# A 192-channel mixing block: products cut in 128 and 64 channel rows instead of 96 and 96

## The diff under test

The 192 channels are taken as 128 and 64. One pass of an output uses all 128 rows of TensorE, the second only 64. The transposed inputs lie so that channels 0 to 127 are on all partitions of one half of the tile, and channels 64 to 191 on all partitions of the other. An output with an even number takes 0 to 127 and then the last 64 channels from partitions 64 to 127; an output with an odd number takes 64 to 191, and then the first 64 channels from partitions 0 to 63. The full passes of several outputs stand together, and after them their 64-row passes. K, V and R become one run of passes for all three, and their semaphore counts follow at its end, one after the other. The attention output is ordered in the same way. The weights are loaded by more and smaller transfers, and the transposes have 128 columns for 96.

```diff
-        wkvr = low(HC, [2, 3 * C]).rearrange("p c (w n) -> p c w n", w=3)
+        wkvr = low(P, [5, C])
-        wkf = sb("wkf", [HC, 2, HID])
+        wkf = sb("wkf", [P, HID + HID // 2])
...
+        def rest(odd):
+
+            return slice(0, 64) if odd else slice(64, P)
...
+                def split(dst, src, ready):
+
+                    def columns(odd):
+                        return src.rearrange("p c (k e n) -> p c k e n", e=2, n=P)[:, :, :, odd, :]
+                    load(wide(dst, 0)[0:HC], columns(0)[:, 0], ready)
+                    load(wide(dst, 0)[HC:P], columns(0)[0:P - HC, 1], ready)
+                    load(wide(dst, 1)[0:P - HC], columns(1)[64:HC, 0], ready)
+                    load(wide(dst, 1)[P - HC:P], columns(1)[:, 1], ready)
+                    load(narrow(dst, 0), columns(0)[P - HC:HC, 1], ready)
+                    load(narrow(dst, 1), columns(1)[0:64, 0], ready)
...
-                            mm = pe.transpose(dst[0:HC, c, j * P:(j + 1) * P], src[:, j, c * HC:(c + 1) * HC],
-                                              ident[:, :])
+                            mm = pe.transpose(dst[:, c, j * P:(j + 1) * P], src[:, j, c * 64:c * 64 + P], ident[:, :])
...
+                def third(bank, w, x, k, done):
+
+                    for m in range(3 * k, 3 * k + 3):
+                        pe.matmul(bank(m), w[:, m * P:(m + 1) * P], x[:, m % 2, :],
+                                  start=True, stop=False, skip_group_check=True)
+                    for m in range(3 * k, 3 * k + 3):
+                        r = rest(m % 2)
+                        pe.matmul(bank(m), w[r, HID + m // 2 * P:HID + (m // 2 + 1) * P], x[r, 1 - m % 2, :],
+                                  start=False, stop=True, skip_group_check=True).then_inc(s[done], 1)
...
                     if g >= 2:
                         pe.wait_ge(s["relu0"], (g - 1) * HCH)
-                    part(0, slot(K_SLOT))
-                    if g >= 2:
                         pe.wait_ge(s["gate"], g - 1)
-                    part(1, slot(V_SLOT))
-                    part(2, slot(R_SLOT))
...
+                    for w in range(3):
+                        pe.matmul(up(w), wkvr[:, w, 0:P], hT[:, w % 2, :], start=True, stop=False, skip_group_check=True)
+                    for w in range(3):
+                        r = rest(w % 2)
+                        pe.matmul(up(w), wkvr[r, 3 + w // 2, 0:P], hT[r, 1 - w % 2, :],
+                                  start=False, stop=True, skip_group_check=True)
+                    for w in range(3):
+                        for half in range(2):
+                            pe.matmul(low(w, half), wkvr[:, w, P:C], hT[:, w % 2, tokens(half)],
+                                      start=True, stop=False, skip_group_check=True)
+                    for w in range(3):
+                        r = rest(w % 2)
+                        for half in range(2):
+                            mm = pe.matmul(low(w, half), wkvr[r, 3 + w // 2, P:C], hT[r, 1 - w % 2, tokens(half)],
+                                           start=False, stop=True, skip_group_check=True)
+                        mm.then_inc(s["kvr"], 1)
...
-                    for m in range(HCH):
-                        if g == END and m == 2:
-                            pe.wait_ge(s["xf"], EARLY * 2 + 2)
-                        for c in range(2):
-                            mm = pe.matmul(slot(UP[m // 2])[:, m % 2, 0:GT], wkf[:, c, m * P:(m + 1) * P],
-                                           hT2[:, c, :], start=c == 0, stop=c == 1)
-                        mm.then_inc(s["up"], 1)
+                    if g == END:
+                        pe.wait_ge(s["xf"], EARLY * 2 + 2)
+                    for k in range(2):
+                        third(lambda m: slot(UP[m // 2])[:, m % 2, 0:GT], wkf, hT2, k, "up")
```

More of the change, by code:

```diff
@@ L200, in mix_and_expand @@
         cb = sb("cb", [P, C])
-        lnv = sb("lnv", [HC, 4, 2])
-        wkvr = low(HC, [2, 3 * C]).rearrange("p c (w n) -> p c w n", w=3)
+        lnv = sb("lnv", [P, 2, 4])
+        lnr = sb("lnr", [P, 2, 4, 2])
+        wkvr = low(P, [5, C])
         wo = sb("wo", [P, 2, C])
-        wkf = sb("wkf", [HC, 2, HID])
-        wrf = sb("wrf", [HC, 2, C])
+        wkf = sb("wkf", [P, HID + HID // 2])
+        wrf = sb("wrf", [P, 2, C])
         wvf = sb("wvf", [P, HCH, C])
@@ L208, in mix_and_expand @@
         rate = sb("rate", [P, 2, 2])
-        w0 = sb("w0", [HC, 2, HID])
+        w0 = sb("w0", [P, HID + HID // 2])
         w1 = sb("w1", [P, HCH, C])
@@ L223, in mix_and_expand @@
         hx = sb("hx1", [P, 3, C])
-        hT = low(HC, [2, GT])
-        hT2 = sb("hT2", [HC, 2, GT])
-        xf = sb("xf", [HC, 2, GT])
+        hT = low(P, [2, GT])
+        hT2 = sb("hT2", [P, 2, GT])
+        xf = sb("xf", [P, 2, GT])
         KK = low(P, [2 * ROWS, TS])
@@ L265, in slot, with wide, narrow @@
             return PS[:, 2 * k:2 * k + 2, :]
+        def rest(odd):
+            return slice(0, 64) if odd else slice(64, P)
+        def wide(w, odd):
+            return w[:, 0:HID].rearrange("p (k e n) -> p k e n", e=2, n=P)[:, :, odd, :]
+        def narrow(w, odd):
+            return w[rest(odd), HID:HID + HID // 2].rearrange("p (k n) -> p k n", n=P)
         def rows(ps):
@@ L300, in mix_and_expand @@
         s = {n: sem("p1_" + n) for n in (
-            "first", "second", "text0", "text1", "text2", "conv_w", "positions", "kvr_w", "mix_w", "alphas", "late", "win_in", "decfirst", "consts", "setup", "embedded",
+            "first", "second", "text0", "text1", "text2", "conv_w", "positions", "kvr_w", "ln_in", "lnv", "mix_w", "alphas", "late", "win_in", "decfirst", "consts", "setup", "embedded",
             "var1", "var2", "var3", "rstd1", "rstd2", "rstd3", "x0", "norm1", "norm2", "norm3",
@@ L306, in mix_and_expand @@
             "wmax_all", "var4s", "rstd4s", "norm4", "turned4", "xg", "wout_in", "qk", "qk_in", "v4", "v4_in")}
-        NL = 6
+        NL = 14
         K_SLOT, V_SLOT, R_SLOT, ATTN, MIX_TURN, FIRST_TURN = 0, 1, 2, 0, 0, 2
@@ L346, in _ @@
                 load(dec[:, :, :], a["decfirst"], "decfirst")
-                load(lnv[:, :, :], a["ln"], "kvr_w")
-                load(wkvr[:, :, :, :], a["w_kvr"], "kvr_w")
+                for dst, src in ((lnr[0:HC, 0], a["ln"]), (lnr[HC:P, 0], a["ln"][0:P - HC]),
+                                 (lnr[0:P - HC, 1], a["ln"][64:HC]), (lnr[P - HC:P, 1], a["ln"])):
+                    load(dst, src, "ln_in")
+                for dst, src in ((wkvr[0:HC, 0:3:2, :], a["w_kvr"][:, 0, 0:3:2, :]),
+                                 (wkvr[HC:P, 0:3:2, :], a["w_kvr"][0:P - HC, 1, 0:3:2, :]),
+                                 (wkvr[0:P - HC, 1, :], a["w_kvr"][64:HC, 0, 1, :]),
+                                 (wkvr[P - HC:P, 1, :], a["w_kvr"][:, 1, 1, :]),
+                                 (wkvr[64:P, 3:5, :], a["w_kvr"][P - HC:HC, 1, 0:3:2, :]),
+                                 (wkvr[0:64, 3, :], a["w_kvr"][0:64, 0, 1, :])):
+                    load(dst, src, "kvr_w")
                 load(alpha[:, 0, :], a["alpha_e"].to_broadcast([P, 3]), "alphas")
@@ L351, in _ @@
                 load(hmask[:, :, :], a["hmask"], "alphas")
-                load(cut[:, :], a["cut"], "alphas")
+                load(cut[P - HC:P, :], a["cut"][0:HC, :], "alphas")
+                load(cut[0:P - HC, :], a["cut"][0:P - HC, :], "alphas")
                 text(2)
@@ L356, in _ @@
                 load(wo[64:P, 1, :], a["Wo"][P:C, :], "mix_w")
-                load(wkf[:, :, :], a["Wk_f"], "mix_w")
+                split(wkf, a["Wk_f"], "mix_w")
                 load(bfc[:, :], a["b_fc"], "late")
                 load(bpr[:, :], a["b_proj"].to_broadcast([P, C]), "late")
-                load(wrf[:, :, :], a["Wr_f"], "late")
+                for dst, src in ((wrf[0:HC, 0, :], a["Wr_f"][:, 0, :]), (wrf[HC:P, 0, :], a["Wr_f"][0:P - HC, 1, :]),
+                                 (wrf[0:P - HC, 1, :], a["Wr_f"][64:HC, 0, :]), (wrf[P - HC:P, 1, :], a["Wr_f"][:, 1, :])):
+                    load(dst, src, "late")
                 load(wvf[:, :, :], a["Wv_f"], "late")
-                load(w0[:, :, :], a["w_fc"], "late")
+                split(w0, a["w_fc"], "late")
                 load(w1[:, :, :], a["w_proj"], "late")
@@ L472, in embed @@
                     mm.then_inc(s["embedded"], 1)
-                def part(w, ps):
-                    r = rows(ps)
-                    for c in range(2):
[L478 to L484, removed]
                 def first_turn(g):
@@ L495, in keys_values_receptance, with up, low, tokens @@
                         pe.wait_ge(s["relu0"], (g - 1) * HCH)
-                    part(0, slot(K_SLOT))
-                    if g >= 2:
                         pe.wait_ge(s["gate"], g - 1)
-                    part(1, slot(V_SLOT))
-                    part(2, slot(R_SLOT))
+                    def up(w):
```

(70 more changed lines are left out.)

## The computation

```python
h = concat([conv_patches(x) + pos, txt], axis=1)      # tokens x 192
a = layernorm(h)                                      # then, inside the mix block:
h1 = ln(a) * w1 + b1
k, v, sr = h1 @ Wk.T, h1 @ Wv.T, sigmoid(h1 @ Wr.T)   # 192 -> 192
y = bi_wkv(decay / T, first / T, k, v)                # scans over the tokens, both ways
a = a + (sr * y) @ Wo.T                               # 192 -> 192
h2 = ln(a) * w2 + b2
kf = square(relu(h2 @ Wk_f.T))                        # 192 -> 768
a = a + sigmoid(h2 @ Wr_f.T) * (kf @ Wv_f.T)          # 192 -> 192, 768 -> 192
h = h + a
f = gelu(layernorm(h) @ W0.T + b0)                    # 192 -> 768, W0 scaled by mixed factors
h = h + f @ W1.T + b1                                 # 768 -> 192
```

## The kernel as it stood

| | before |
|---|---|
| time, median of 3 runs | 1014.97 us (1014.81 to 1019.4) |
| the profiled execution, its own time | 1013.64 us |
| its span in the profile | 1011.8 us |
| TensorE busy in the span | 755.8 us (75%) |
| VectorE, ScalarE, GpSimd busy | 670.7, 445.4, 295.1 us |
| stretch 25 to 60 us: TensorE busy, granted clock | 32.19 of 35 us, 0.55 |
| stretch 87 to 420 us (the rounds): TensorE, VectorE busy, clock | 317.35 and 266.95 of 333 us, 1.00 |
| stretch 420 to 480 us (the last group): TensorE busy, clock | 59.98 of 60 us, 1.00 |

### One profiled run, no edit

How to read it: one execution, slowest core, us unless ns; L and a number is a source line. 1 busy time by engine, 2 the same in 40 slices (tenths; PEclk the granted TensorE clock), 3 DMA queues, 4 the chain that set the end, 5 groups by cost and what they waited for, 6 DMA issues and landing times. The chain is left out here.

```text
span 1011.8 us, 14471 instructions
## 1 busy us (share of the span) xinstructions
PE 755.8 (75%) x5186; PEld 579.8 (57%) x5187; DVE 670.7 (66%) x1180; ACT 445.4 (44%) x758; POOL 295.1 (29%) x233
## 2 busy tenths in 40 slices
PE   4948999999999999999236227502652999999990
PEld 3426766676767667766125116301551888888880
DVE  6899979897887983254695999788459222222225
ACT  2424554656554544244527938752510222222223
POOL 2313324041413320000272820000201365556540
PEclk8559999999999999999655555555555899999995
DMA  7100000000000000000000000000830111111117
GB/s 211 44 24 1 24 1 24 2 23 4 21 1 1 1 1 1 1 1 1 1 1 2 1 0 2 1 0 0 189 162 12 36 53 56 54 56 54 48 34 280
DMA packets 17428, 36.13 MB, mean 36 GB/s; under 512 B 4831, under 2 KB 11751, under 8 KB 17248
## 3 DMA queue, kind: packets, MB, share of 16 engines
q1 hardware_dynamic: 12096, 25.31, 8.1%
q0 software_dynamic: 5280, 10.14, 3.5%
HBM read 25.99 MB, written 10.13 MB: 36 GB/s over the span
## 5 line engine op out<-in xcount | busy, mean ns | idle before, releaser
L2199 ACT ACTIVATE xT<-PS 128x256 f32<-128x256 f32 x55 | 21.1, 384 | 176.3 <-PE PS L2146 176.3
L2248 DVE COPY yb<-PS 128x192 f32<-128x192 f32 x55 | 19.7, 358 | 111.1 <-PE PS L2172 111.1
L2129 POOL DMA_INDIRECT y_rows<-yb,rows_to x55 | 64.6, 1174 | 74.1 <-DVE yb L2248 73.8
L399 POOL TENSOR_TENSOR rs<-vp,neghalf 128x3 f32<-128x3 f32 x16 | 18.5, 1158 | 216.3 <-DVE vp L883 208.8
L2172 PE MATMUL PS<-W,hT 128*128 x440 | 81.1, 328 | 0.0
L2159 PE MATMUL PS<-xT,Wb 128*128 128x128 f32 x440 | 74.6, 293 | 0.0
L2172 PEld LDWEIGHTS PS<-W,hT 128*128 128x128 f32 x440 | 70.9, 192 | 0.1
L572 PE MATMUL PS<-hT,wkf 96*128 96x384 f32 x192 | 65.2, 497 | 1.3 <-ACT hT L764 1.3
L2123 POOL DMA_INDIRECT xb<-x_rows,rows_from x55 | 54.0, 983 | 40.8 <-POOLq L1800 24.4
L2159 PEld LDWEIGHTS PS<-xT,Wb 128*128 128x128 f32 x440 | 61.9, 195 | 7.1 <-issue 0.7
L541 PE MATMUL PS<-xf,w 96*128 96x384 f32 x192 | 63.9, 489 | 0.0
(11 more groups left out here) (347 smaller groups left out, 1853.6 us busy)
## 6 DMA issues: line engine op xcount, KB each, us to landing
yk<-y_rows SPq DMA_DIRECT2D x8, 576.0 KB, 7.6
W<-in_w SPq DMA_DIRECT2D x1, 3072.0 KB, 20.7
LA<-in_patches SPq DMA_DIRECT2D x7, 384.0 KB, 3.1
x_rows<-X SPq DMA_DIRECT2D x4, 576.0 KB, 18.9
out_dram<-H SPq DMA_DIRECT2D x4, 576.0 KB, 3.7
hc<-in_text SPq DMA_DIRECT2D x8, 192.0 KB, 2.4
W<-in_w SPq DMA_DIRECT2D x2, 768.0 KB, 9.4
W<-in_w SPq DMA_DIRECT2D x2, 512.0 KB, 13.8
```

What stands on the lines that cost most here:

```text
L2129: gp.indirect_dma_start(Y_rows, bass.IndirectOffsetOnAxis(blocks["to"][:, b:b + 1], 0), yb[:, b % 2, :], None, bounds_check=2 * B * T - 1, ...
```

## A guess before measuring

The prediction took a loop from K through VectorE, GpSimd and ScalarE back to TensorE as the bound. To 1015 us it added 17 for six rounds, with +5 opening and -5 closing: 1032; it predicted 1031 us, range 1016 to 1046.

## Measured

Slower: a run takes 1.8% more time than it did.

| | before | after |
|---|---|---|
| time, median | 1014.89 us (4 runs) | 1034.74 us (4 runs, 1029.72 to 1035.48) |
| ratio to before, 95% interval | | 1.0175 (1.0132 to 1.0219) |
| profiled execution: time, span | 1013.64, 1011.8 us | 1035.48, 1033.6 us |
| TensorE busy in the span | 755.8 us | 737.5 us |
| stretch 87 to 420 us: TensorE busy, granted clock | 317.35 us, 1.00 | 290.18 us, 0.94 |

The account below looks back on a forecast made before the run.

Parts of the forecast that it names:

- a loop through four engines: Per group: K, scan, VectorE's chain, GpSimd, ScalarE, mix block's second product, next K; claimed to set the period, not TensorE's work.
- The sign: Mix block's second product on TensorE waits 1.72 us for ScalarE's squared ReLUs; this pause was taken to show what sets the period.
- K's new time: In the K, V, R product, K would end 5.1 us after the start instead of 2.19, so 2.9 us later.
- Six rounds, 17 us: Six passes round the loop through the engines, with K finishing 2.9 us later, would add 17 us in all.
- The opening, 5 us: Start of the kernel: K of the first group, at half clock, and more loads would add about 5 us.
- The closing part, -5 us: End of the kernel, where TensorE has no such pauses, would give back about 5 us.
- the gain of an expansion: In each of two expansions per round, overlap would save TensorE 1.0 us; used for the case where TensorE's own work bounds.

## Review

### Why the prediction was right

- **What sets the round.** The prediction said that the rounds (one for each group of 384 tokens) go at the pace of a loop through four engines and not of TensorE's work: K's product, VectorE's scan and what follows it, GpSimd's inverse square roots, ScalarE's normalizing and squared ReLUs, the closing product of the mix block, the next K. This is the main cause of the loss, and the runs show it from three sides. The change finishes K 2.9 us later in each round (the copy of K starts 5.30 us after the product began, 2.40 before), and the usual round takes 48.18 us instead of 45.25. With K's passes put first and everything else of the change kept, a round with no slow product in it takes 45.58 us and the kernel 1019.76 us instead of 1034.74. With only the order of K, V and R altered in the kernel before, so that K comes 2.58 us later, a round takes 2.59 us more and the kernel 1035.96 us (4.9 us of that lie behind the last scan and not in the rounds). The row cut itself is not what costs most of the time; the grouping that came with it, which lets K wait for the passes of V and R, is.
- **TensorE busy, and yet not the bound.** It was busy 95% of the rounds before, which speaks for a bound. Leaving out about 4 us of its work in each of six rounds (half a channel sum of the feed-forward expansion) gave 1017.78 us, no gain at all against 1014.36. The sign was a pause of 1.72 us in a round: something else ended last there.
- **K's new time.** Forecast: 5.1 us of passes for K, 2.9 us later than before. The copy of K began 5.30 us after the product's start, exactly 2.90 later. The figures for a pass and for a change of shape were read from the product of before and held. That row halves would work side by side as column halves do was assumed, and held too: six 64-row instructions took 1.49 us, where one after the other would take 2.0.
- **Six rounds, 17 us.** From the second scan of K to the eighth the kernel lost 19.0 us: 16.9 by K and about 2.1 by the first closing product, which took 8.20 us instead of 6.12 at a granted clock of 0.69 on average. That second part was not foreseen, and it is not shown that the change brings it: in another run the same product took 7.72 us behind instructions that were those of the kernel before.
- **The opening, 5 us.** It was 2.6 us: the first scan came at 31.21 us instead of 28.60, and the second lost nothing more. (The first scan is sure to about 1 us only: with half an expansion left out, which changes nothing so early, it came at 27.69.) The forecast counted K's passes at half clock all through and added loads; but the clock rose on the way, and the lower channels' full passes of the first group took 1.13 us there (28.14 to 29.27 us of the trace), no more than the 1.12 of a later round.
- **The closing part, -5 us.** It gave back 0.3 us. This term was mis-sized. The forecast did not say what its 5 us are made of; elsewhere it put the gain of an expansion at 1.0 us, and an expansion became only 0.6 us shorter (7.13 us for 7.74), since the 64-row passes of three outputs make two steps and two changes of shape. Most of that went into new waits: three of the six outputs become ready close together, and one wait moved ahead of the whole expansion. Two rows of the closing part in TensorE's timeline of the kernel after:

```profile
403.56 2.17 PE L504 MATMUL PS<-hT,wkf 128*128 128x384 f32 x6 [1.18 <-ACT xf L824]
...
413.19 6.12 PE L646 MATMUL PS<-wvf,kf 128*128 128x192 f32 x36 [0.34 <-ACT kf L838]
```

- **The sum.** 17 + 5 - 5 was forecast; 19.0 + 2.6 - 0.3, and 0.5 in the second layer, make the 21.8 us by which the profiled spans differ. That the total is close to the forecast is partly luck: against the terms of the sum, the closing part came out 4.7 us worse and the low clock added 2.1, and the opening, 2.4 us better, made up for a part of that.
- **What stays open.** With K's passes first the changed kernel is still 5.4 us slower than before. The profile puts 2.0 to K's remaining 0.33 us in six rounds, and 1.7 each to three products at a low clock, and it has an opening that is 1.0 us shorter; that the clock is the rest was read from the rows of one execution and not tried by itself. The kernel before, too, took from 1012.12 to 1019.63 us in 19 runs.

### What to carry to other kernels

Before grouping passes of several outputs so that they overlap, look which output is waited for first: its own finish time can matter more than the sum. An engine that is busy 95% of a stretch need not be its bound. If it pauses in each round, follow that pause back through the engines; if this comes round to the same instruction, what lies on that loop sets the time, and work off it costs or gains little. If the passes are to be regrouped, the output on the loop goes first and alone, and the others share; here that took back 14.5 of the 19.85 us, and still gained nothing over the kernel before.

### What the runs showed that was not expected

Taking work from TensorE can cost time. Where its pause had grown, the clock in several places fell to its lower level, 1.2 GHz, in stretches that the kernel before passed at 1.00, and the passes there were slower. With half an expansion left out in six groups, TensorE paused 5.18 us in the last round instead of 1.31; the 36 passes behind that took 7.13 us for 6.02, at a granted clock of 0.77, and the way from the last scan of K to the second layer took 1.9 us more. In the kernel before with K, V and R regrouped, TensorE paused 3.53 us there instead of 0.28, and the same way took 4.9 us more, with an expansion of 11.08 us instead of 8.01 in it.

In the rounds this mostly did no harm, because the products behind the longest pause are not on the loop: in one round after the change the transposes behind a wait of 3.31 us took 1.54 us instead of 0.86, and the round still grew only by K's 2.9 us.

Not every slow product is due to an edit. The first closing product of the mix block took 6.12 us before, 8.20 after the change, 7.80 in the changed kernel with K's passes put first, and 7.72 in the kernel before with half an expansion left out in six groups. In this last one it comes 20 us ahead of the first shortened expansion, so nothing had been taken from TensorE yet. One profile of each kernel does not tell how often this product is slow in the kernel before.
